# In 8 of 64 states GpSimd forms the driving term of the selective scan from a broadcast B row

## The diff under test

For 8 states (POOLED) the C row's DRAM copy is widened to hold B too, the B row is broadcast by DMA into one of two SBUF slots (br), and GpSimd multiplies it by du into one of two SBUF slots (bdu). GpSimd does so right after its product with C of the state 3 earlier. VectorE's scan of such a state reads bdu and waits for the semaphore `pooled`; TensorE's spread and VectorE's product of that state are gone.

```diff
+POOLED = [N + 5, N + 11, 2 * N + 3, 2 * N + 11, 3 * N + 2, 3 * N + 6, 3 * N + 10, 3 * N + 14]
+POOL_LEAD = 3
...
-        c_rows = nc.dram_tensor("c_rows", (K, N, T), FP32, kind="Internal").ap()
+        bc_rows = nc.dram_tensor("bc_rows", (K, 2 * N, T), FP32, kind="Internal").ap()
+        br = sb("br", [D, 2, T])
+        bdu = sb("bdu", [D, 2, T])
...
-                sp.dma_start(c_rows[k], cb[N:2 * N]).then_inc(rows_out, 16)
+                sp.dma_start(bc_rows[k], cb[:]).then_inc(rows_out, 16)
...
+                    if n + 2 in POOLED:
+                        j = POOLED.index(n + 2)
+                        if j >= 2:
+                            sp.wait_ge(pooled, j - 1)
+                        sp.dma_start(br[:, j % 2], bc_rows[k, n % N + 2:n % N + 3].broadcast_to([P, T])).then_inc(brow_in[j % 2], 16)
...
+                    if n + POOL_LEAD in POOLED:
+                        j = POOLED.index(n + POOL_LEAD)
+                        pool.wait_ge(brow_in[j % 2], 16 * (j // 2 + 1))
+                        pool.wait_ge(du_ready, POOLED[j] // N + 1)
+                        if j >= 2:
+                            pool.wait_ge(scanned, POOLED[j - 2] + 1)
+                        nc.gpsimd.tensor_tensor(bdu[:, j % 2], br[:, j % 2], du[:, POOLED[j] // N % 2, :], ALU.mult).then_inc(pooled, 1)
...
                 def times_b(q):
                     n = k * N + BODY * i + q
-                    if n in SCALED:
+                    if n in SCALED or n in POOLED:
                         return
...
                 def scan(q):
                     n = k * N + BODY * i + q
                     dve.wait_ge(da_ready, n + 1)
-                    if n in SCALED:
-                        dve.wait_ge(b_ready, n + 1)
+                    driving = driven(q)
+                    if n in POOLED:
+                        driving = bdu[:, POOLED.index(n) % 2]
+                        dve.wait_ge(pooled, POOLED.index(n) + 1)
+                    elif n in SCALED:
+                        dve.wait_ge(b_ready, broadcasts_through(n))
...
                         if n in SCALED:
                             turn_scaled(n)
-                        else:
+                        elif n not in POOLED:
                             spread_b(k, n)
```

More of the change, by code:

```diff
@@ L194, in hybrid_kernel @@
             sem(n) for n in ("bt_ready", "bt_kept", "dut_ready", "dut_kept", "scaled_ready"))
+        brow_in = [sem(f"brow_in{i}") for i in range(2)]
+        pooled = sem("pooled")
         rows_kept, rows_out = sem("rows_kept"), sem("rows_out")
@@ L224, in row_loads, with broadcasts_through, products_through @@
             return 16 * ((n - N) // ROWS + 1)
+        def broadcasts_through(n):
+            return n + 1 - sum(m <= n for m in POOLED)
+        def products_through(n):
+            return n + 1 - sum(m <= n for m in POOLED) - sum(m <= n for m in SCALED)
         def groups_through(S):
@@ L302, in _ @@
                         sp.wait_ge(weighted, n - ROWS + 1)
-                    sp.dma_start(cr[:, row_slot(n)], c_rows[k, n % N:n % N + 1].broadcast_to([P, T])).then_inc(row_in[row_slot(n)], 16)
+                    sp.dma_start(cr[:, row_slot(n)], bc_rows[k, N + n % N:N + n % N + 1].broadcast_to([P, T])).then_inc(row_in[row_slot(n)], 16)
+                    if n + 2 in POOLED:
[3 more added lines that the diff above has]
+                        sp.dma_start(br[:, j % 2], bc_rows[k, n % N + 2:n % N + 3].broadcast_to([P, T])).then_inc(brow_in[j % 2], 16)
             for b in range(B):
@@ L451, in scale_state @@
                 if j >= 2:
-                    act.wait_ge(b_ready, SCALED[j - 2] + 1)
+                    act.wait_ge(b_ready, broadcasts_through(SCALED[j - 2]))
                 for t in range(NT):
@@ L634, in scan @@
                     dve.wait_ge(da_ready, n + 1)
-                    if n in SCALED:
-                        dve.wait_ge(b_ready, n + 1)
+                    driving = driven(q)
[3 more added lines that the diff above has]
+                    elif n in SCALED:
+                        dve.wait_ge(b_ready, broadcasts_through(n))
                     else:
-                        dve.wait_ge(b_used, n + 1 - sum(m < n for m in SCALED))
+                        dve.wait_ge(b_used, products_through(n))
                     wait(dve, weighted, n - BODY + 1)
                     nc.vector.tensor_tensor_scan(hs[:, q, :], da[:, q].rearrange("p b l -> p (b l)"),
-                                                 driven(q), 0.0, ALU.mult, ALU.add).then_inc(scanned, 1)
+                                                 driving, 0.0, ALU.mult, ALU.add).then_inc(scanned, 1)
                 times_b(0)
```

## What the kernel has to compute

```python
def _selective_scan(u, delta, A, Bm, Cm, Dv):
    def step(h, inp):
        dt, bt, ct, ut = inp
        h = jnp.exp(dt[..., None] * A) * h + (dt * ut)[..., None] * bt[:, None, :]
        return (h, jnp.einsum('bdn,bn->bd', h, ct))
    ...
    _, ys = jax.lax.scan(step, h0, xs)
    return jnp.moveaxis(ys, 0, 2) + Dv[None, :, None] * u
...
ys = jax.vmap(_selective_scan)(xs, delta, A, Bst, Cst, Ds)
y = ys.sum(0)
```

## Baseline

| | |
|---|---|
| time, median of 2 runs | 214.94 us (212.29 to 217.58) |
| the profiled execution's own time | 215.45 us |
| its span in the trace | 213.7 us |
| VectorE busy over the span | 160.3 us (75%) |
| GpSimd busy over the span | 96.0 us (45%) |
| TensorE matmul busy over the span | 200.3 us (94%) |
| VectorE scans (L640), 64 | 75.0 us, 1203 ns each |
| VectorE products B du (L630), 48 | 31.9 us, 677 ns each |
| GpSimd products h C (L383), 47 + 16 | 59.0 + 20.2 us, 1273 and 1272 ns each |
| C row broadcasts, 48 DMAs of 256 KB | 3.3 us from issue to landing |

### Profiler output for the unedited kernel

One profiled execution on the slowest core, in us unless ns is written; L12 is line 12 of the kernel. 1 busy time (PEld: TensorE's weight loads), 2 busy tenths in 40 slices (PEclk: granted clock), 3 DMA queues, 4 the chain that ended last, 5 costly groups with the idle time before them and its releaser, 6 DMA issues.

```text
span 213.7 us, 2554 instructions
## 1 busy us (share of the span) xinstructions
PE 200.3 (94%) x749; PEld 86.7 (41%) x751; DVE 160.3 (75%) x261; ACT 136.7 (64%) x247; POOL 96.0 (45%) x117
## 2 busy tenths in 40 slices
PE   6998999999999998799999979989999999999992
PEld 2443434463334533354334326746233333333331
DVE  4700699999999999999999976584665953843843
ACT  3442899998989889989788602554863443543531
POOL 7900676778889878898888950000000000000000
PEclk9769999999999999999999999999999999999998
DMA  4799973500144565464755300000000000000000
GB/s 113 196 209 170 202 140 102 201 2 2 46 151 153 151 222 165 152 179 133 246 184 184 120 0 0 0 0 3 0 0 0 0 5 0 0 0 0 3 2 25
DMA packets 15685, 18.48 MB, mean 86 GB/s; under 512 B 8005, under 2 KB 8710, under 8 KB 15670
## 3 DMA queue, kind: packets, MB, share of 16 engines
q1 hardware_dynamic: 15574, 18.28, 31.0%
q10 hardware_dynamic: 96, 0.03, 0.1%
HBM read 18.07 MB, written 0.23 MB: 86 GB/s over the span
## 4 chain that ended last, share of the span: by engine, by line
PE 63%; POOL 23%; issue 7%; DVE 3%; DMA 1%; POOLq 1%; ACT 1%; DVEq 0%
POOL rings L383 22%; PE ps L1106 19%; PE ps L889 11%; PE ps L1121 10%; PE ps L858 5%; PE ps L1004 2%; PE ps L914 2%; PE ps L931 1%; PE ps L826 1%; PE ps L852 1%; DMA xg<-x_grp_dram 1%; PE ps L875 1%; PE ps L1128 1%; PE ps L1000 1%; PE ps L880 1%
## 5 line engine op out<-in xcount | busy, mean ns | idle before, releaser
L640 DVE TENSOR_TENSOR_SCAN rings<-rings,ps 128x512 f32<-128x512 f32 x64 | 75.0, 1203 | 0.4
L889 PE MATMUL ps<-rings,ident 128*128 128x512 f32 x128 | 68.4, 617 | 6.0 <-POOL rings L383 5.6
L383 POOL TENSOR_TENSOR rings<-rings,cr 128x512 f32<-128x512 f32 x47 | 59.0, 1273 | 10.2 <-DVE rings L640 10.1
L797 DVE TENSOR_TENSOR rings<-ps,si 128x512 f32<-128x512 f32 (+1 forms) x44 | 30.4, 691 | 25.4 <-ACT si L557 24.4
L475 ACT ACTIVATE rings<-delta,a_neg 128x510 f32<-128x510 f32 x64 | 43.8, 711 | 5.6 <-DVE rings L640 5.5
L557 ACT ACTIVATE si<-ps 128x512 f32<-128x512 f32 (+1 forms) x44 | 26.3, 597 | 32.8 <-PE ps L1106 32.5
L1106 PE MATMUL ps<-fd,wup 64*128 64x512 f32 (+1 forms) x176 | 41.5, 607 | 0.6 <-DVE fd L732 0.5
L889 PEld LDWEIGHTS ps<-rings,ident 128*128 128x128 f32 x128 | 21.0, 189 | 28.5 <-POOL rings L383 24.8
L630 DVE TENSOR_TENSOR ps<-ps,du 128x512 f32<-128x512 f32 x48 | 31.9, 677 | 0.9 <-PE ps L1004 0.6
L1106 PEld LDWEIGHTS ps<-fd,wup 64*128 64x128 f32 (+1 forms) x176 | 15.9, 182 | 24.5 <-issue 14.1
L383 POOL TENSOR_TENSOR rings<-rings 128x512 f32<-128x512 f32 x16 | 20.2, 1272 | 7.3 <-DVE rings L640 6.0
(11 more groups left out here) (183 smaller groups left out, 173.1 us busy)
## 6 DMA issues: line engine op xcount, KB each, us to landing
cr<-c_rows SPq DMA_DIRECT2D x48, 256.0 KB, 3.3
wup<-w_up_dram SPq DMA_DIRECT2D x8, 341.0 KB, 5.1
wdn<-w_down_dram SPq DMA_DIRECT2D x4, 160.0 KB
w_conv<-conv_w_dram SPq DMA_DIRECT2D x1, 576.0 KB, 4.2
wdn<-w_down_dram SPq DMA_DIRECT2D x4, 128.0 KB
xg<-x_grp_dram SPq DMA_DIRECT2D x1, 128.0 KB, 2.7
xc<-x_chan_dram SPq DMA_DIRECT2D x1, 128.0 KB, 2.8
xt<-x_tok_dram SPq DMA_DIRECT2D x1, 128.0 KB, 2.8
```

What stands on the lines that cost most here:

```text
L383: nc.gpsimd.tensor_tensor(hc[:, q], hs[:, q], cr[:, row_slot(n)] if k else cs[:, q], ALU.mult).then_inc(weighted, 1)
L640: nc.vector.tensor_tensor_scan(hs[:, q, :], da[:, q].rearrange("p b l -> p (b l)"), driven(q), 0.0, ALU.mult, ALU.add).then_inc(scanned, 1)
L797: nc.vector.tensor_tensor(gated[0:rows, S % GATED, :], ps[0:rows, BANK_H + 2 * (S % 3) + 1, :], si[0:rows, S % 2, :], ALU.mult).then_inc(g ...
L889: nc.tensor.matmul(ps[:, BANK_Y, :], ident[:], hc[:, q % BODY, :], start=False, stop=last_state).then_inc(y_ready if last_state else summe ...
```

## On the chip

Change in run time: +5.2%.

The changed kernel takes 223.71 us (median of 11 runs, 223.15 to 226.89) against 214.72 us (median of 10, 212.26 to 217.75): 9.0 us more. A twelfth run of the changed kernel, which this median leaves out, took 220.37 us. The ratio to the kernel before, from the faster runs of each kernel alone, is 1.052, 95% interval 1.0463 to 1.0577: slower. The profiled executions differ by less, 221.9 us of span against 213.7, or 8.2 us.

What follows compares the result with a forecast made beforehand. GpSimd was to replace VectorE as the limit: 57 x 1.26 = 71.8 us against 71.4, with a 0.7 us gap staying, about +1 us at the end of the scans, the rest unchanged: 214.5 us, range 211.5 to 218.5.

Steps and rivals of the forecast that it cites:

- What bounds the kernel: Directions 1 to 3: VectorE sets the pace before; GpSimd becomes the limit after, 71.8 us without any gap against 71.4.
- VectorE's saving: Directions 1 to 3: 8 products of 0.67 us leave VectorE, 5.4 us in all, all on the path.
- GpSimd's load: Directions 1 to 3: 8 new products want 10.1 us against 9.6 idle; 57 x 1.26 = 71.8 us against 71.4.
- the pace of 1.26 us: GpSimd's products back to back: 8.84/7 = 1.26 us each, used for all 57.
- The idle time left: GpSimd in direction 1: a gap of some 0.7 us stays after the change.
- the stages: Direction 1 gains, to about 24.7 us; direction 2 wants 23.9, about as now; direction 3 wants 25.2 against 24.
- The step that failed: Sum at the end of the scans, about +1 us: no time added for pooled scans reading both inputs from SBUF.
- the strongest counter-argument: Stalls not overlapping, or slower SBUF scans beside GpSimd, add up to half of 10.1 us: 220 us; chance 0.09.

## Afterwards

### Why the prediction was wrong

**The main cause.** The change made the scan of 8 states read both inputs from SBUF, and such a scan and a GpSimd multiply exclude each other. Beside a GpSimd without gaps the scan took 2.2 us instead of 1.2, and a product with C behind it 2.2 instead of 1.27. The stretch meant here runs from the start of GpSimd's first product with C in direction 1 to the start of its last. With nothing altered but the scan's input, read from PSUM again (an older term, so only the time counts), it fell from 78.3 to 71.3 us. It was 70.1 before the change. So 7.0 of the 8.2 us are this exclusion and 1.2 are everything else: GpSimd's load, the DMA rows and the waits.

The Trainium skill, "SBUF — State Buffer", section "Who interferes with whom", says that a VectorE instruction with two SBUF inputs contends with a GpSimd instruction that reads SBUF, and that one with at most one SBUF input, outside certain modes, does not. The trace of the changed kernel agrees with both: beside a busy GpSimd the scans with both inputs in SBUF took 2.20 us in the median, the 56 with one input in PSUM 1.20 us.

**What bounds the kernel: right.** I said that VectorE set the pace and that GpSimd would take over. VectorE was busy 26.00 of 26.00 us in direction 1's window before; after, GpSimd has 24.97 of 26 there and VectorE 24.12. With the scans back on PSUM GpSimd is still the fuller one: it is idle for 2.1 us before its products with C, VectorE for 4.6 us before its scans.

**VectorE's saving: right as a size, worth nothing.** For the 8 products that VectorE no longer makes I took 5.4 us off; they went (31.9 to 26.6 us). As GpSimd set the end, that no longer moved it, and it was outweighed by 8 x (2079 - 1202) ns = 7.0 us of longer scans anyway.

**GpSimd's load: right as a sum, in part by luck.** I forecast about 1 us more from 57 operations in the place of 49. With the same load and the scans back on PSUM it was 1.2 us. But the pace of 1.26 us came from seven products in 8.84 us, which hold 0.16 us of gaps (6 x 1.235 + 1.27 = 8.68 us without); three without a gap, below, give 1.235 us, so 57 operations take 70.4 us and not 71.8. The idle time left was 2.1 us and not 0.7. The two errors nearly cancel. Nor did the stages come as I split them: I had direction 1 gaining 1.3 us and direction 3 giving it back. From the first product with C of one direction to that of the next, with the scans on PSUM, direction 1 took 25.5 us against 25.0 before, direction 2 24.9 against 24.3, and direction 3, to the start of the last one, 20.9 us in both.

**The step that failed** is the price in the sum of the scan's new operand: none. I had the collision only as half of the strongest counter-argument, "a scan that reads both inputs from SBUF beside a busy GpSimd runs slower", priced at 220 us with the chance of 0.09 for slower. Its price was 0.88 us for each scan at the end of the stretch (7.0 / 8). The trace of before could not give the price: all 64 scans there read one input from PSUM, so their 1203 ns beside a busy GpSimd said nothing of a scan with two SBUF inputs.

**Why it costs so much here.** The exclusion is paid twice, on VectorE and on GpSimd, and what matters is the engine without slack. Back to back GpSimd starts a product every (3.74 - 1.27) / 2 = 1.235 us, by a timeline row of the kernel before, three products in 3.74 us:

```profile
106.00 3.74 POOL L383 TENSOR_TENSOR rings<-rings,cr 128x512 f32<-128x512 f32 x3 [0.43 <-DVE rings L640]
```

"Held" is what its products with C take beyond their 1273 ns of before. Its account for the stretch, with its last product:

| kernel | GpSimd's operations at 1.235 | held, 47 x (mean - 1273 ns) | idle before C products | sum | measured |
|---|---|---|---|---|---|
| as changed | 57: 70.4 | 47 x 154 ns = 7.2 | 2.1 | 79.7 | 79.6 |
| scans from PSUM | 70.4 | -0.2 | 2.1 | 72.3 | 72.6 |
| 4 scans from SBUF, directions 1 and 2 | 70.4 | 3.4 | 2.1 | 75.9 | 76.0 |
| 4 scans from SBUF, direction 3 | 70.4 | 3.4 | 2.1 | 75.9 | 76.3 |

The 0.4 us missing in the last row is a wait of GpSimd for a B row by DMA, before its product for a pooled state; in the second row it is 0.2 us.

Where GpSimd still had idle time, the same collision cost little. With VectorE's own product written to SBUF in the 8 states and no GpSimd work added, GpSimd was held for 5.7 us (4.8 on its products with C, 0.9 on one product with u), nearly all of it out of its idle time. VectorE, which set the pace there, spent 1.4 us more on its scans, and the stretch grew by 1.7 us. Without the GpSimd products but with the scans on SBUF, VectorE's saving and the collision cancelled: 70.2 us against 70.1 before. So the loss is the two parts together: the added load took away GpSimd's gaps (10.2 to 2.1 us), and the SBUF operand then put every collision on the path.

**What stays open.** The two traces differ by 8.2 us, all in the stretch; the medians differ by 9.0 us, and the ratio of 1.052 would be some 11 us. The remainder is smaller than the 5 to 7 us over which each kernel's times spread, and I have not traced it. No run shows what the change would cost with a right result and the 8 scans reading from PSUM. That GpSimd's holding rather than VectorE's longer scans sets the 7.0 us rests on the account above and on GpSimd's 2.1 us of idle time; no run separated the two, since each collision makes both.

### What to carry to other kernels

When work moves between VectorE and GpSimd, look at where each operand of the untouched instructions lies afterwards, not only at who has time. A VectorE operation that got one input from PSUM ran free beside GpSimd; with that input in SBUF, the two took turns. The price was small while GpSimd had gaps (1.7 us for 8 such scans), and full once the move had filled them (7.0 us), so the gaps and the operand have to be costed together.

### What the runs showed of the hardware

- A 128x512 f32 scan took 1.19 to 1.22 us with one input in PSUM, whatever GpSimd did. With both in SBUF it took 1.19 to 1.20 us when it found GpSimd idle or within 0.1 us of the end of a multiply, and up to 2.22 us when it started just behind a multiply of 1.27 us.
- Scan and multiply alternate: in a row of GpSimd multiplies without gaps, a waiting scan went in behind the one that was running, and the next multiply, held until the scan was done, was recorded with 2.2 us. The records hold the waiting, so an unchanged instruction with a few long instances, at an unchanged median (1272 ns, maximum 2216), is the sign to look for.
- VectorE's one last product with C, both inputs in SBUF, behaved alike: it took 0.74 us in the trace before, where GpSimd's last product had 0.2 us left when it started, and 1.68 us in the changed kernel, where 1.1 us were left.
